# Tile 0's 64-channel convolution group moved to the matrix engine, tile 1's first norm moved ahead of the weight setup

## The diff under test

For tile 0 alone, group B is convolved by TensorE: GpSimd makes nine 128x128 matrices, each the identity scaled by the tap's column of weights; ScalarE copies B with its zero border from PSUM to SBUF; nine fp32 products, each on a shifted view of 256 columns, add up in bank 4, three of them ahead of tile 1's LN1 transposes and six behind; ScalarE copies the sum to cB. VectorE keeps group A of tile 0 and both groups of all other tiles. On ScalarE, tile 1's LN1 scaling goes ahead of the w_out scalings, and tile 2's goes to the iteration after. The weight setup on TensorE, which stood ahead of and behind tile 1's LN1 transposes and w_in, goes one iteration later, behind the transposes of tile 0's convolution and ahead of its mixing; its sums go to bank 0 in place of banks 4 and 5, so tile 2's LN1 transposes, which use bank 0, go behind the mixing products. Later pieces of the setup go later too.

```
+            def setup_diag():                                   # GpSimd
+                pool.wait_ge(s["cols_loaded"], 16)
+                pool.wait_ge(s["ident_loaded"], 16)
+                for k in range(9):
+                    pool.tensor_scalar(diag[:, k * P:(k + 1) * P], ident[:, :], col(f"kB{k}"), None, ALU.mult)\
+                        .then_inc(s["diag_ready"], 1)
...
+                    if peeled(f, 0) and grp == 1:               # ScalarE, first_taps
+                        act.activation(p_first[:, :], pB[:, 0:p_first.shape[1]], ACT.Copy)\
+                           .then_inc(s["tap0_done"], 1)
+                        continue
...
+                if peeled(i, 1):                                # ScalarE, body0
+                    normalize1(2)
+                    setup_w_out()
+                    setup1()
+                elif tile_known(f):
+                    split1()
...
+                if peeled(i, 1):                                # behind the copies of mixed
+                    split1()
...
                 if first_w_in:
                     first_taps(f)
-                    setup_on()
-                if peeled(i, 0):
-                    setup1()
-                    setup_w_out()
-                    first_taps(f, [0])
-                    setup_m1()
+                if peeled(i, 1):
+                    setup_w1()
+                if peeled(i, 2):
+                    setup_m1()
...
-                normalize1(n)
+                if not peeled(i, 0):
+                    normalize1(n)
...
-                if peeled(i, 0):
-                    setup_w1()
-                    first_taps(f, [1])
-                elif not first_w_in:
+                if first_w_in:
+                    setup_on()
+                else:
+                    if peeled(i, 0):
+                        act.wait_ge(s["first_b_psum"], 1)
+                        act.activation(cB[0][:, :], bank[4][:, 0:TOKENS], ACT.Copy).then_inc(s["first_b_ready"], 1)
                     first_taps(f)
...
+                        if peeled(c, 0) and grp == 1:           # VectorE, tap
+                            continue
...
+            def first_conv_b(taps):                             # TensorE
+                pe.wait_ge(s["tap0_done"], 2)
+                for k in taps:
+                    pe.wait_ge(s["diag_ready"], k + 1)
+                    dy, dx = TAPS[k]
+                    last = pe.matmul(bank[4][:, 0:TOKENS].rearrange("c (r w) -> c r w", w=SIDE),
+                                     diag[:, k * P:(k + 1) * P], image(p_first, AT_B + dy * ROW + dx),
+                                     start=k == 0, stop=k == 8)
+                    if k == 8:
+                        last.then_inc(s["first_b_psum"], 1)
...
             def w_in_b(f):
-                wait(pe, s["conv_step"], 16 * f)
+                if f == 1:
+                    pe.wait_ge(s["tap0_done"], 2)
+                elif f > 1:
+                    pe.wait_ge(s["conv_step"], conv_count(f - 1, 8, 1))
...
                 if peeled(i, 0):                                # TensorE, body0
-                    setup_w_out()
-                if tile_known(f):
-                    ...LN1 transposes
+                    first_conv_b(range(TAPS_AHEAD))
+                if peeled(i, 1):
+                    setup1()
+                    setup_w_out()
+                elif tile_known(f):
+                    ln1_transposes()
                 if peeled(i, 0):
-                    setup1()
+                    first_conv_b(range(TAPS_AHEAD, 9))
+                if peeled(i, 2):
+                    setup2()
...
+                if peeled(i, 1):                                # behind the mixing products
+                    ln1_transposes()
```

More of the change, by code:

```diff
@@ L84 @@
 W0_EARLY = 576
-WARM_UP = 5
+WARM_UP, TAPS_AHEAD = 5, 3
 W1 = {"Wu": (0, 96), "Wg": (96, 192), "A": (192, 288), "m1": (288, 672), "m2": (672, 960)}
@@ L135, in build @@
         onbA, onbB = sb("onbA", P), sb("onbB", P)
+        p_first, diag = sb("p_first", AT_B + IMG + ROW + 2), sb("diag", 9 * P)
         w1_f, m1_f, ug_f = sb("w1_f", 384), sb("m1_f", 384), sb("ug_f", 2 * D)
@@ L188, in build @@
             "onb_ready", "wo_psum", "wo_copied", "wo_ready", "brow_ready", "w1_high", "w1_low",
-            "lhs1_ready", "l1_psum", "l1_copied", "prep_high", "prep_low",
+            "lhs1_ready", "diag_ready", "first_b_psum", "first_b_ready", "l1_psum", "l1_copied", "prep_high", "prep_low",
             "x_loaded", "bn1_step", "var1_ready", "ln1_step", "xn1_ready", "trx_done", "x1_split", "x1_lo",
@@ L260, in p_home, with conv_count @@
             return pM if c == 1 else pA
+        def conv_count(c, k, grp):
+            return k if c == 0 else 16 * c - 8 + 2 * k - 1 + grp
         def tap_views(c, k):
@@ L368, in body0, with ln1_std @@
                 n, f, c, m, g = i + 2, i + 1, i, i - 1, i - 2
+                def ln1_std():
+                    pool.wait_ge(s["var1_ready"], n + 1)
+                    wait(pool, s["xn1_ready"], 4 * n)
+                    inverse_std(rs1, var1, s["ln1_step"])
+                if peeled(i, -1):
+                    setup_diag()
+                if peeled(i, 1):
+                    ln1_std()
                 if tile_known(f) and not peeled(f, 0):
@@ L378, in body0 @@
                     add_row(x_tile(g), x2[:, :], rows[:, D:2 * D], s["x2b_ready"])
[L379 to L382, removed]
+                if tile_known(n) and not peeled(i, 1):
+                    ln1_std()
                 if peeled(i, -1):
                     setup_lhs1()
-                if peeled(i, 0):
-                    setup_w1_low()
                 if tile_known(m):
@@ L391, in body0 @@
                     if peeled(i, 1):
+                        setup_w1_low()
+                    if peeled(i, 3):
                         setup2()
@@ L487, in setup_w_out @@
                 act.wait_ge(s["wo_psum"], 1)
-                act.activation(brow_p[:, :], bank[4][:, P:P + D], ACT.Copy).then_inc(s["wo_copied"], 1)
-                act.activation(wo_mean[:, :], bank[4][:, 2 * P:2 * P + D], ACT.Copy, scale=-1.0 / INNER)\
+                act.activation(brow_p[:, :], bank[0][:, P:P + D], ACT.Copy).then_inc(s["wo_copied"], 1)
+                act.activation(wo_mean[:, :], bank[0][:, P + D:P + 2 * D], ACT.Copy, scale=-1.0 / INNER)\
                    .then_inc(s["wo_copied"], 1)
                 for j in range(HJ):
-                    act.activation(B[f"b1_{j}"], bank[4][:, j:j + 1], ACT.Identity, bias=col(f"b1_{j}"))\
+                    act.activation(B[f"b1_{j}"], bank[0][:, j:j + 1], ACT.Identity, bias=col(f"b1_{j}"))\
                        .then_inc(s["wo_copied"], 1)
@@ L501, in setup1 @@
                 for k, name in enumerate(("u", "g")):
-                    act.activation(B[name][0:D], bank[5][0:D, 2 * D + k:2 * D + k + 1], ACT.Identity,
+                    act.activation(B[name][0:D], bank[0][0:D, HJ + k:HJ + k + 1], ACT.Identity,
                                    bias=col(f"b{name}", D)).then_inc(s["l1_copied"], 1)
                 for j in range(HJ):
-                    act.activation(B[f"m1_{j}"], bank[5][:, 2 * D + 2 + j:2 * D + 3 + j], ACT.Identity,
+                    act.activation(B[f"m1_{j}"], bank[0][:, HJ + 2 + j:HJ + 3 + j], ACT.Identity,
                                    bias=col(f"m1_{j}")).then_inc(s["l1_copied"], 1)
-                act.activation(ug_f[0:D, :], bank[5][0:D, 0:2 * D], ACT.Copy).then_inc(s["l1_copied"], 1)
+                act.activation(ug_f[0:D, :], bank[0][0:D, P + 2 * D:P + 4 * D], ACT.Copy).then_inc(s["l1_copied"], 1)
             def setup_m1():
                 act.wait_ge(s["l1_psum"], 2)
-                act.activation(m1_f[0:D, :], bank[4][0:D, 0:384], ACT.Copy).then_inc(s["l1_copied"], 1)
+                act.activation(m1_f[0:D, :], bank[7][0:D, 0:384], ACT.Copy).then_inc(s["l1_copied"], 1)
             def setup2():
@@ L568, in body0, with split1 @@
                     split3(0)
-                if tile_known(f):
+                def split1():
                     act.wait_ge(s["trx_done"], f + 1)
@@ L597, in body0 @@
                     first_taps(f)
-                    setup_on()
-                if peeled(i, 0):
-                    setup1()
-                    setup_w_out()
-                    first_taps(f, [0])
+                if peeled(i, 1):
+                    setup_w1()
+                if peeled(i, 2):
                     setup_m1()
-                if peeled(i, 1):
+                if peeled(i, 3):
                     setup2()
@@ L772, in tap @@
                         else:
-                            dve.wait_ge(s["conv_step"], 16 * c + 2 * k - 3 + grp)
+                            dve.wait_ge(s["conv_step"], conv_count(c, k - 1, grp))
                         dve.scalar_tensor_tensor(out=acc, in0=src, scalar=col(f"k{'AB'[grp]}{k}"), in1=acc,
@@ L933, in setup_w_in, with keep_warm @@
```

(50 more changed lines are left out.)

## The program it belongs to

```
h     = layernorm(x) * n1_g + n1_b
p     = h @ w_in + b_in                       # 96 -> 192 channels
local = depthwise_conv3x3(p, k_conv)          # 192 channels, zero padding
mixed = 0.25*(lr + rl + tb + bt)(local) + local   # four exponential scans
x     = x + layernorm(mixed) @ w_out + b_out
x     = x + gelu(layernorm(x) @ w1 + b1) @ w2 + b2
# second block: layernorm, gates u and g, 8 recurrent steps h = g*(h @ A) + (1-g)*u, layernorm, MLP
```

## The kernel as it stood

| what | value |
|---|---|
| time, median of 3 (lowest to highest) | 255.13 us (254.86 to 256.97) |
| profiled execution, time and span | 256.83 us, 255.0 us |
| TensorE (PE) busy | 234.7 us, 92% |
| VectorE (DVE) busy | 189.3 us, 74% |
| ScalarE (ACT) busy | 132.3 us, 52% |
| GpSimd (POOL) busy | 124.8 us, 49% |
| mean granted TensorE clock | 0.957 |

### One profiled run, no edit

One profiled execution on the slowest core, in us unless ns is written; L12 is line 12 of the kernel. 1 busy time (PEld: TensorE's weight loads), 2 busy tenths in 40 slices (PEclk: granted clock), 3 DMA queues, 4 the chain that ended last, 5 costly groups with the idle time before them and its releaser, 6 DMA issues.

```text
span 255.0 us, 4080 instructions
## 1 busy us (share of the span) xinstructions
PE 234.7 (92%) x1358; PEld 188.8 (74%) x1358; DVE 189.3 (74%) x468; ACT 132.3 (52%) x296; POOL 124.8 (49%) x157
## 2 busy tenths in 40 slices
PE   8699667999999999998999789999999999999875
PEld 6487354979797878795787557878787878887764
DVE  5892999899999999993466578685859596777310
ACT  3628673767676756464725336263553628260530
POOL 6221869494949493939148081615353443333110
PEclk9855999999999999999999999999999999999957
DMA  6622000000000000000000000000100000100010
GB/s 144 225 63 62 5 0 0 3 1 0 0 3 1 3 1 0 0 3 0 0 4 0 0 0 3 0 31 1 36 0 31 3 31 0 33 0 32 0 33 31
DMA packets 5621, 4.99 MB, mean 20 GB/s; under 512 B 512, under 2 KB 5344, under 8 KB 5600
## 3 DMA queue, kind: packets, MB, share of 16 engines
q1 hardware_dynamic: 5168, 4.49, 5.7%
q10 hardware_dynamic: 432, 0.23, 0.6%
HBM read 3.15 MB, written 1.57 MB: 19 GB/s over the span
## 4 chain that ended last, share of the span: by engine, by line
PE 63%; DVE 15%; DMA 9%; POOL 4%; issue 4%; ACT 3%; DVEq 0%; POOLq 0%; ACTq 0%
PE bank L1048 9%; DMA x_all<-in_x 9%; PE pM L1238 7%; PE pA L1048 6%; PE pM L1004 5%; PE bank L1136 5%; PE pM L987 5%; PE bank L982 5%; PE pM L988 4%; PE pM L989 4%; DVE cA L774 3%; DVE st L697 3%; DVE cB L774 2%; PE bank L1170 2%; DVE xl L743 1%
## 5 line engine op out<-in xcount | busy, mean ns | idle before, releaser
L320 POOL TENSOR_TENSOR rs<-var,power 128x4 f32<-128x4 f32 x32 | 32.5, 1015 | 52.1 <-DVE var L701 52.0
L774 DVE SCALAR_TENSOR_TENSOR cA<-pA,cols,cA 128x528 f32<-128x528 f32 x56 | 42.4, 756 | 0.7 <-ACT cA L555 0.6
L774 DVE SCALAR_TENSOR_TENSOR cB<-bank,cols,cB 128x256 f32<-128x256 f32 x64 | 30.4, 475 | 3.4 <-ACT cB L555 3.4
L844 DVE SCALAR_TENSOR_TENSOR q<-th,bank 96x256 f32<-96x256 f32 x48 | 20.0, 417 | 11.8 <-PE bank L1048 10.9
L1238 PEld LDWEIGHTS pM<-w,hid 128*128 128x128 f32 x192 | 25.5, 200 | 1.3
L982 PE MATMUL bank<-ident,xn 128*96 128x128 f32 x128 | 20.1, 280 | 5.9 <-POOL xn L327 3.6
L1238 PE MATMUL pM<-w,hid 128*128 128x96 f32 x192 | 25.4, 280 | 0.0
L1048 PE MATMUL pA<-q,a_half 96*96 96x256 f32 x96 | 24.8, 381 | 0.2
L317 POOL TENSOR_TENSOR xl<-xc,xh 96x512 fp32r<-96x512 f32 x15 | 19.0, 1269 | 10.4 <-ACT xh L465 10.4
L1136 PE MATMUL bank<-local,mix 128*128 128x384 f32 x64 | 22.1, 488 | 0.8 <-ACT local L565 0.8
L982 PEld LDWEIGHTS bank<-ident,xn 128*96 128x96 f32 x128 | 14.2, 129 | 10.3 <-POOL xn L327 4.1
(11 more groups left out here) (205 smaller groups left out, 572.8 us busy)
## 6 DMA issues: line engine op xcount, KB each, us to landing
x_all<-in_x SPq DMA_DIRECT2D x8, 192.0 KB, 2.5
out<-y SPq DMA_DIRECT2D x8, 192.0 KB, 2.0
w<-in_w SPq DMA_DIRECT2D x1, 480.0 KB, 3.5
w<-in_w SPq DMA_DIRECT2D x1, 336.0 KB, 5.6
mix<-in_mix SPq DMA_DIRECT2D x1, 256.0 KB, 5.1
w<-in_w SPq DMA_DIRECT2D x1, 144.0 KB, 3.0
rows<-in_rows ACTq DMA_DIRECT2D x1, 144.0 KB, 5.1
w<-in_w SPq DMA_DIRECT2D x1, 96.0 KB, 5.2
```

The source lines that it names most:

```text
L320: pool.tensor_tensor(rs[:, :], var[:, :], power[:, :], ALU.pow).then_inc(step, 1)
L774: dve.scalar_tensor_tensor(out=acc, in0=src, scalar=col(f"k{'AB'[grp]}{k}"), in1=acc, op0=ALU.mult, op1=ALU.add).then_inc(s["conv_step"], 1)
L844: dve.scalar_tensor_tensor(out=moved(c, k + 1)[0:D, half(h)], in0=th[c % 2][0:D, half(h)], scalar=1.0, in1=step_bank(k, h), op0=ALU.add, o ...
```

## Measured

Faster: a run takes 1.1% less time than it did.

The changed kernel takes 0.9893 of the time of the kernel before, 95% interval 0.9853 to 0.9933: 1.1% faster, some 252.3 us beside 255. That ratio leaves out executions more than 1.5% above their kernel's fastest, 3 of 12 before and 7 of 12 after, the profiled one after (256.18 us, span 254.4) among them; over all executions the medians are equal (254.99 us both) and the means are 255.8 and 254.4 us.

| kernel | executions | mean granted clock of an execution, lowest to highest (mean) | time of those at the highest clock |
|---|---|---|---|
| before | 42 | 0.944 to 0.973 (0.961) | 253.88 to 254.26 us |
| after | 12 | 0.964 to 1.000 (0.975) | 250.27 us |

The account below looks back on a forecast made before the run. VectorE's order of work was taken to carry the pipeline in the first 35 us. Tile 0's residual near 30 us gains about 5, displaced setup takes back 0.5: 255.1 - 4.5 = 250.6 us, range 248.5 to 254.5.

Parts of the forecast that it names:

- The freed taps and the earlier first taps: VectorE, head: eight B taps removed, group A ends near 17.1 us, not 19.23; tile 1's first taps there by about 17.
- The price of the products: TensorE, head: 18 added records of 256 columns take 4.1 us at full clock, 8.2 at half.
- VectorE's wait for mixed: Within tile 1's convolution: VectorE waits about 1 to 2 us, as setup precedes tile 0's mixing and ScalarE copies sums first.
- The clock was to stay up: TensorE, around 10 us: products partly fill the empty stretch after which the clock fell to half; it was expected to stay up.
- Tile 0's residual near 30 us, 5 us gained, by order: End of the head: tile 0's residual starts near 30 us in place of 34.75, a gain of about 5 us.
- two stretches of VectorE ahead of tile 1's taps, 2.4 and 3.37 us: VectorE, head: both waits go with tile 1's LN1 and w_in early; with the freed taps, some 8 us of earlier start.
- displaced setup takes back 0.5, the rest of the pipeline is shifted: After the head: setup displaced into the next iterations takes back 0.5 us; the rest of the pipeline is shifted.
- the 4.5 us put down to order: Whole kernel: the net gain forecast, taking 255.1 us to 250.6.
- The named rival: Head: clock still half, w_in of tile 1 about 19 us, mixing beyond 30, time near 257; no chance of its own given.

## Afterwards

### Why the time lay within the forecast range and the cause was half wrong

The main cause of the 1.1% is TensorE's clock in the head, the first 25 us. The kernel before had it at half for 13.6 us there, the changed kernel in its profile for 3.4. The kernel before with no work moved, and only dummy products that nobody reads put in to keep TensorE busy, took 0.9886 of its time (0.9848 to 0.9923), as much as the whole change gives (0.9893). With the clock at 1.000 throughout, that kernel took 251.2 us, against 253.9 to 254.3 in the executions of the kernel before at its highest clock, 0.973: the head's 13.6 us at half clock cost some 2.9 us. The one execution of the changed kernel at clock 1.000 took 250.27 us, so about 0.9 us is left for the order of work. The Trainium skill ("TensorE: Matmul & The Clock Gate", HAM oscillation — how this bites in real kernels) reckons the penalty of a throttled stretch as its length times one half; for 13.6 us that is an estimate of 6.8 us by its rule. The measurement decides: 2.9 us in the head, where VectorE convolves tile 0 from 9.87 to 19.23 us without a wait while the clock is at half from 11.4. Near 144 us, where VectorE waits for TensorE at most of its steps, some 3.3 us at half clock took 1.6 in the profile after, which agrees with the rule.

- **The freed taps and the earlier first taps.** Group A alone was to end near 17.1 us; it ended at 17.05. Tile 1's first taps were to be there by about 17; they came at 18.51, with the wait for group B gone: TensorE's last six products, up to 17.02 us, and w_in of tile 1 behind them held them up. One term was left out: GpSimd took 5.25 us to make the nine matrices, so tile 1's inverse deviation came at 10.93 us instead of 9.35 and its LN1 scaling at 12.01 instead of 11.33. In this profile TensorE waited only 0.19 us for that, 1.13 where the clock was full.
- **The price of the products.** 4.1 us at full clock were forecast; with the clock full they took 4.3 (1.56 and 2.76). VectorE's wait for mixed, forecast at 1 to 2 us, was 0.88.
- **The clock was to stay up.** It did not: in the profile after it fell at 11.0 us, though the empty stretch had shrunk from 1.8 to 0.55 us. But it was back at 14.4 instead of 25.0, and one of 12 executions of the changed kernel had it full throughout. The prediction treated this as a side condition, and it was the larger part of the gain.
- **Tile 0's residual near 30 us, 5 us gained, by order.** The place was right (29.85 us) and the reason half wrong. The prediction took two stretches of VectorE ahead of tile 1's taps, 2.4 and 3.37 us, for waits that the order of work made. (Of the 2.4, 0.62 were statistics.) In the kernel before at full clock, with dummy products and nothing moved, the first is gone but for the statistics and the second is 2.49 us: the rest of them was the clock. From VectorE's first tap tile 0's residual comes 24.9 us later in the kernel before, 22.1 with the clock held full by dummy products, and 19.3 in the changed kernel with the clock held so: 2.8 us for the clock, about 2.8 for order.
- **The step that failed: "displaced setup takes back 0.5, the rest of the pipeline is shifted".** With the clock full, the iteration from tile 0's to tile 1's residual takes 14.17 us after and 12.77 before: 1.4 us taken back, not 0.5. So half of the order's 2.8 us was gone one iteration later. The trace names the path: TensorE waits 1.33 us for ScalarE's copy of the folded MLP weight, which now stands behind the two copies that w_out needs; w_out's products stand behind that wait, and VectorE waits 2.06 us for them. An earlier place for this copy was not tried, so that the copy is the reason is read from the trace and not shown by a run. In the profiled execution a fall of the clock near 34.9 us took 1.2 us more, one near 144 us another 1.6 (2.37 us ahead of the kernel before at 141 us, 0.81 at 155).
- **What is left of order.** Once the clock is taken out, the order is worth about 1 us: one execution of the changed kernel at clock 1.000 had a span of 248.5 us, the kernel before with dummy products 249.4 at the same clock; with dummy products in both, three executions of each at a mean clock of 0.993 are 1 us apart, and at the start of the second block the profiles are 1.3 us apart. It needs all its parts: with the setup moved and the products left out the kernel took 1.0167 of the time (1.0017 to 1.0317), for TensorE was empty and at half clock until 31.4 us; with the products alone 1.0025 (0.9964 to 1.0087), and 253.47 us even at clock 1.000, for the taps still waited 2.4 us twice behind the setup.

The forecast, 250.6 us with a range of 248.5 to 254.5, is what the changed kernel takes when the clock never falls (250.27); in the other eleven executions it falls somewhere, they take 251.45 to 256.24 us, and the ratio makes it some 252.3. That this lies in the range is in part luck: of the 4.5 us put down to order about 1 came from it, the clock gave the 2.9 that made up most of the rest, and the later falls, which the forecast did not have, took some of it back. The named rival, a clock at half all the same, w_in of tile 1 held to about 19 us, mixing to beyond 30 and a time near 257, did not occur as told: the clock fell, but for 3.4 us, w_in started at 16.67 us and the mixing products at 22.41.

What stays open is where the later falls come. They differ between executions of the same kernel: the changed kernel's spread from 250.27 to 256.24 us at mean clocks of 1.000 to 0.964. The fall near 144 us shows in two of the three profiles of the changed kernel, with and without dummy products, and in none of the five others; whether the change brings it is not shown. The Trainium skill ("TensorE: Matmul & The Clock Gate", What's actually happening) calls the count of matmuls that run before the clock first rises "run-variable". It speaks of that first rise, not of later falls, and no run here shows it: all eight profiles start with the clock granted in full.

### What to carry to other kernels

Before the gain of a reordering is put down to waits, hold the clock in the kernel before with products that nobody reads, in the stretches where TensorE is empty, and compare at equal granted clock; here that alone gave 0.9886, as much as the change. The mean clock is not enough unless it is 1.000, for half clock cost 2.9 us of 13.6 in the head and 1.6 of 3.3 near 144 us: at a mean of 0.973 the kernel before took 253.88 to 254.26 us and the changed kernel 255.27. Work moved out of a stretch that waits goes somewhere: read the iteration it lands in, for a copy of 0.49 us placed ahead of a product on the path went with a loss of 1.4. A trace of one execution is one place of the clock's falls: list the granted clock of every execution beside its time.

### What the runs showed of the hardware that was not expected

- The clock can fall while TensorE's records leave no gap: in the changed kernel with five dummy products near 33 us it was busy for 1.00 of every microsecond from 14 to 22 us, and the clock went to half at about 21.5, among the setup's products. The profile of the changed kernel itself, whose clock had been at half from 11.0 to 14.4 us, has no fall at these products.
- An empty stretch does not always bring a fall: the kernel before had TensorE empty from 36.96 to 39.68 us at full clock throughout, and the kernel with the diagonal products alone never left full clock, with TensorE empty for 1.53 us up to 26.11.
- At the end of the second block a fall near 243.5 us, to 250.3, goes with 9.28 us from VectorE's last output tile but one to the last (242.77 to 252.05, the profile before), where 6.36 pass at full clock (240.09 to 246.45, the kernel before with fifteen dummy products): 2.9 us, as much as the head.
- GpSimd took 0.58 us for one 128x128 product of a matrix and a column of scalars, against 0.35 for the 96x96 ones behind it.
